# Attention kernel: the inverse softmax sums in the values' own PSUM bank, the bank given back behind the multiplication

## The chip, the core and the metric

The kernel runs on one core of a Trainium2 chip. The metric is device time in microseconds of one execution. PE is TensorE (matmuls), DVE is VectorE, ACT is ScalarE, POOL is GpSimd, SP is the queue that issues DMAs. SBUF is the working memory, PSUM the eight banks that PE writes.

## What is computed

A transformer layer on x of shape [4, 256, 512] in float32: attention with 32 query heads and 8 key/value heads of 16 dimensions, rotary embedding and a causal mask, a layer norm behind its residual, then a feed-forward part with a gated mixture of low-rank adapters and a second layer norm. The part that the change touches is the division in the softmax and the product with the values:

```
scores = jnp.einsum('bhqd,bhkd->bhqk', q, k) * scale
scores = jnp.where(causal, scores, jnp.finfo(scores.dtype).min)
attn = jax.nn.softmax(scores, axis=-1)
out = jnp.einsum('bhqk,bhkd->bhqd', attn, v)
out = out.transpose(0, 2, 1, 3).reshape(batch, seq_len, N_HEADS * HEAD_DIM)
return jnp.einsum('bso,do->bsd', out, w_o)
x = _layernorm(x + _L0_attn_ref(x, ...)); x = _layernorm(x + _L0_ffn_ref(x, ...))
```

## The kernel before

The work on attention is cut into 32 units (4 batches x 8 key/value heads, UNITS), each with the four query heads of one key/value head. Every engine runs its own hand-written queue, and they meet at semaphores. In step j, PE makes the scores of unit j (three tiles; DVE takes each tile's row maxima, L925), the transposed scores of unit j - 4 (L532, L534; ACT takes the exponential, L694, and POOL masks the diagonal blocks, L1272), and the product with the values of unit j - 5 (L554). Pieces of the dense work (projections, adapters, feed-forward; L410 to L412) lie between them by a table, PLAN. The order within a step on PE is: two transposed score tiles, two score tiles, the third transposed tile, the values, dense pieces, the third score tile, dense pieces. PE works on few free buffers: each score tile waits until the maximum of the tile two before it is taken, each transposed tile for the exponential two before.

The values go without division. v_one has a column of ones beside the 16 value columns, so the product holds the sum of the exponentials too. All of PE's output of two units, an even and an odd one, lies in one PSUM bank, o_ps (512 columns); the even unit's first matmul starts the bank anew. Call two such units pair n (units 2n and 2n + 1, n = 0 to 15). For pair n DVE does four things:

- read_values(n), L944: a transposition in blocks of 32 from the bank to o_turn in SBUF. It increments o_read
- normalize(n), L949: the reciprocal of the 16 sums per partition, from o_turn to o_inv, both in SBUF
- L951: the multiplication of o_turn by o_inv, broadcast over 16 columns, back into o_turn (256 columns)
- L956: a second transposition into attn. ACT rounds it to aT_hi (L703), POOL takes the rest as aT_lo (L1278), and these feed the output projection ("wo")

In step 2n + 6 read_values(n) stands on DVE behind the second maximum of the step (and a layer norm's sum and statistics, where there are any), and normalize(n) near the end of the step, behind the third maximum and everything else. PE's values of unit 2n + 2, the next even one, come in step 2n + 7. They wait for o_read (L549), that is for L944 of pair n. The last pairs follow a list of their own (from PLAN[33], and the calls at L1191 to L1195); the feed-forward task ("ffn", 3, 0) takes the bank over at the end (L422).

Of the kernel before, what the change touches and what calls it, by code (L numbers as in the profile page):

```python
# [6 lines left out]
F32 = mybir.dt.float32  # L7
# [3 lines left out]
ALU = mybir.AluOpType  # L11
# [3 lines left out]
P = 128  # L15
B, S, D = 4, 256, 512
NT = S // P
KC = D // P
G, R, DH = 8, 4, 16
# [13 lines left out]
QUAD = 2 * DH  # L33
UNITS = B * G
# [39 lines left out]
def build(nc, xT, x, wqkv, wo, wb, ag, bw, bbase, bthr, tab, out):  # L74
    ctx = ExitStack()
    with ctx:
        def sb(name, shape, dt):
            return ctx.enter_context(nc.sbuf_tensor(name, shape, dt))

        def sem(name):  # L80
            return ctx.enter_context(nc.semaphore(name))
# [23 lines left out]
        m_part = [sb(f"m_part{i}", [NT * GROUP * R, P], BF16) for i in range(2)]  # L105
        prob = sb("prob", [P, PROBS, PCOLS], F32)
        o_turn = sb("o_turn", [P, 2, S // QUAD, QUAD], F32)
        o_inv = sb("o_inv", [P, 2, S // QUAD], F32)
        attn = sb("attn", [P, 2, S], F32)
        aT_hi, aT_lo = (sb(n, [P, 2, PAIRS, S], F32R) for n in ("aT_hi", "aT_lo"))  # L110
        yT_hi, yT_lo = (sb(n, [P, NT, KC, P], F32R) for n in ("yT_hi", "yT_lo"))
# [33 lines left out]
        o_ps = ctx.enter_context(nc.psum_tensor("o_ps", [P, 512], F32))  # L145
# [18 lines left out]
        max_in = [sem(f"max_in{i}") for i in range(2)]  # L164
        score_full, score_free = sem("score_full"), sem("score_free")
        st_full, exp_done, masked = sem("st_full"), sem("exp_done"), sem("masked")
        pv_done, o_read, attn_done, attn_hi, attn_lo = sem("pv_done"), sem("o_read"), sem("attn_done"), sem("attn_hi"), sem("attn_lo")
        turn_hi = sem("turn_hi")
        stat_done, rstd_done, ln_done, yb_done = sem("stat_done"), sem("rstd_done"), sem("ln_done"), sem("yb_done")
        gate_act, gate_dve, hw_done = sem("gate_act"), sem("gate_dve"), sem("hw_done")  # L170
# [54 lines left out]
        def nth(task, kinds):  # L225

            return sum(t[0] in kinds for t in order[:order.index(task)])
# [21 lines left out]
        def last_user(task):  # L249

            users = [t for t in begun if banks[t] is banks[task]]
            i = users.index(task)
            return users[i - 1] if i else None
# [147 lines left out]
        def _(pe):  # L401
# [12 lines left out]
            def bank_free(task):  # L414

                owner = last_user(task)
                if task in after_maxima:
                    pe.wait_ge(score_free, 3 * UNITS)
                elif task in after_exps:
                    pe.wait_ge(exp_done, 3 * UNITS)  # L420
                elif task in after_values:
                    pe.wait_ge(o_read, UNITS // 2)  # L422
                elif owner is None:
                    pass
                elif owner[0] == "adapt":
                    pe.wait_ge(h_copied, owner[1] + 1)
                else:
                    pe.wait_ge(acc_free, nth(owner, EVAC) + 1)

            def dense_quarter(task, q):  # L430
# [4 lines left out]
                if q == 0:  # L435
                    bank_free(task)
# [101 lines left out]
            def values(u):  # L538

                b, g = divmod(u, G)  # L540
                odd = g % 2
                i = u % PROBS
                pe.wait_ge(masked, 2 * u + 2)
                if g == 0:
                    pe.wait_ge(v_step, b + 1)
                if u == 0:
                    pe.wait_ge(consts, 5)
                if not odd and u:
                    pe.wait_ge(o_read, u // 2)  # L549
                early = prob[:, i, 0:R * S].rearrange("p (r q) -> p r q", r=R)  # L550
                late = prob[:, i, R * S:PCOLS].rearrange("p (r q) -> p r q", r=R)
                for kb in range(NT):
                    for r in range(R):
                        last = pe.matmul(o_ps[QUAD * r:QUAD * (r + 1), odd * S + kb * P:(odd + 1) * S],  # L554
                                         v_one[:, b % V_RING, kb, g, :], (late if kb else early)[:, r, :],
                                         start=(not odd and kb == 0), stop=True, skip_group_check=True)
                last.then_inc(pv_done, 1)
# [51 lines left out]
            for j in range(STEPS):  # L609
                first, second, third = j < UNITS, 0 <= j - LAG_ST < UNITS, 0 <= j - LAG_PV < UNITS  # L610
                if second:
                    scores_t(j - LAG_ST, 0)
                    scores_t(j - LAG_ST, 1)
                if first:
                    scores(j, 0)
                    scores(j, 1)
                if second and first:
                    scores_t(j - LAG_ST, 2)
                if third:
                    values(j - LAG_PV)  # L620
                if second and not first:
                    scores_t(j - LAG_ST, 2)
                for task in turns(j, False):
                    if task[0] == "max":
                        turn(task)
                dense(j, False)
                if first:
                    scores(j, 2)
                dense(j, True)

            for word in PLAN[STEPS].rstrip(" |").split():
                name, _, q = word.partition(".")
                if name[0] == "S":
                    scores_t(int(name[1:]), int(q))
                elif name[0] == "V":
                    values(int(name[1:]))
                else:
                    task = KINDS[name[0]], int(name[1]), int(name[2])
                    if q:
                        dense_quarter(task, int(q))  # L640
                    else:
                        turn(task)
# [229 lines left out]
        def _(dve):  # L872
            links = [0]

            def link(ins):

                links[0] += 1
                ins.then_inc(dve_chain, 1)
                dve.wait_ge(dve_chain, links[0])
# [66 lines left out]
            def normalize(n):  # L946

                dve.wait_ge(o_read, n + 1)
                link(dve.reciprocal(o_inv[:, :, :], o_turn[:, :, :, DH]))  # L949
                o_norm = o_turn[:, 0, :, :]  # L950
                link(dve.tensor_tensor(o_norm.rearrange("p k (o d) -> p k o d", o=2), o_turn[:, :, :, 0:DH].rearrange("p o k d -> p k o d"),  # L951
                                       o_inv[:, :, :].rearrange("p o k -> p k o").unsqueeze(3).broadcast_to(
                                           [P, S // QUAD, 2, DH]), ALU.mult))
                if n >= 2:
                    dve.wait_ge(attn_lo, n - 1)
                dve.transpose(attn[:, n % 2, :], o_norm.rearrange("p k c -> p (k c)")).then_inc(attn_done, 1)  # L956
# [176 lines left out]
            for j in range(STEPS):  # L1133
# [8 lines left out]
                if j >= UNITS and (j - LAG_PV) % 2:  # L1142
                    read_values((j - LAG_PV) // 2)
                    normalize((j - LAG_PV) // 2)
# [30 lines left out]
                if 0 <= j - LAG_PV < UNITS and (j - LAG_PV) % 2 and j < UNITS:  # L1175
                    normalize((j - LAG_PV) // 2)
# [13 lines left out]
            turn(("yT", 2, 0))  # L1190
            read_values(14)  # L1191
            normalize(14)
            turn(("yT", 2, 1))
            read_values(15)
# [197 lines left out]
```

## Time and profile before

| | us |
|---|---|
| three runs | 220.96, 219.82, 220.77 (median 220.77) |
| profiled execution | 219.56 |
| its span, first to last instruction | 217.8 |
| PE busy | 206.2 (95%) |
| PE weight loads busy | 157.5 (72%) |
| DVE busy | 173.2 (80%) |
| ACT busy | 121.1 (56%) |
| POOL busy | 119.5 (55%) |
| granted TensorE clock | 0.999 of full speed |

Busy time is the sum of what an engine's instructions lasted. Matmuls are pipelined and their ends are modelled, so that PE's starts are surer than its ends. Times of POOL are rough. "L951" is a line of the kernel before. In lists in order of time, a bracket at the end of a row gives how long the engine was idle before it and what released it.

### The profile page before, as it was taken

To read this page: it belongs to the slowest core of one execution; us is meant where nothing else is said; L and a number is where in the kernel's file an instruction comes from. 1 tells how busy PE (TensorE), PEld (TensorE's weight loads), DVE (VectorE), ACT (ScalarE), POOL (GpSimd) and SP (SyncE) were. 2 spreads that over 40 slices of the span, in tenths; PEclk is the share of its full clock that TensorE was granted. 3 is DMA by queue.
4 is the path that set the end of the run, shared out by engine and by line. 5 is a ranking of instruction groups with operands and counts; after the bars stand their busy time and mean duration, and the time that the engine had idled before them with its cause. 6 is when DMAs were issued, how large, how long until landed. Compare 5 with 4: busy or idle time off the path is not lost.

```text
span 217.8 us, 5053 instructions
## 1 busy us (share of the span) xinstructions
PE 206.2 (95%) x1930; PEld 157.5 (72%) x1930; DVE 173.2 (80%) x355; ACT 121.1 (56%) x236; POOL 119.5 (55%) x181
## 2 busy tenths in 40 slices
PE   5999999999999998999999999999999979999990
PEld 5999989878677655677776666776666646878870
DVE  6798578989798998977878797869789685594584
ACT  4675616984967474557656344554744558324231
POOL 5000157896899676687865244574243669245042
PEclk9999999999999999999999999999999999999999
DMA  5937920774130955003003920202000030100114
GB/s 201 371 105 190 269 98 5 219 220 155 30 91 3 258 113 142 2 2 101 3 3 82 237 50 4 96 1 99 4 0 5 0 98 5 48 0 3 48 50 144
DMA packets 14824, 19.35 MB, mean 89 GB/s; under 512 B 2512, under 2 KB 8144, under 8 KB 14800
## 3 DMA queue, kind: packets, MB, share of 16 engines
q1 hardware_dynamic: 14224, 18.71, 29.3%
q10 hardware_dynamic: 576, 0.33, 0.5%
q8 instruction: 15, 0.25, 0.5%
q14 instruction: 9, 0.07, 0.1%
HBM read 8.93 MB, written 2.10 MB: 51 GB/s over the span
## 4 chain that ended last, share of the span: by engine, by line
PE 76%; DVE 11%; POOL 5%; issue 3%; ACT 3%; POOLq 0%; DVEq 0%
PE acc L410 11%; PE acc L412 9%; PE acc L411 9%; PE score L509 8%; PE o_ps L554 8%; PE score L512 5%; PE st L534 5%; DVE neg_max L925 3%; PE st L532 3%; PE score L598 2%; PE st L412 2%; PE st L411 2%; PE st L410 2%; DVE o_turn L951 2%; POOL prob L1272 2%
## 5 line engine op out<-in xcount | busy, mean ns | idle before, releaser
L925 DVE TENSOR_REDUCE neg_max<-score 128x2 f32<-128x512 f32 (+1 forms) x96 | 62.3, 675 | 17.1 <-PE score L512 16.6
L694 ACT ACTIVATE prob<-st 128x512 f32<-128x512 f32 x96 | 53.6, 594 | 32.3 <-PE st L534 30.2
L1272 POOL TENSOR_SCALAR_AFFINE_SELECT prob<-prob 128x512 f32<-128x512 f32 x64 | 41.0, 651 | 33.0 <-ACT prob L694 32.3
L509 PE MATMUL score<-k_aug,q_aug 96*128 96x128 bf16 (+1 forms) x256 | 43.9, 248 | 1.4 <-DVE neg_max L925 1.3
L512 PE MATMUL score<-mask_b,ident_b 128*128 128x128 bf16 x256 | 41.8, 219 | 0.0
L509 PEld LDWEIGHTS score<-k_aug,q_aug 96*128 96x128 bf16 x256 | 25.1, 98 | 10.1 <-DVE neg_max L925 3.2
L512 PEld LDWEIGHTS score<-mask_b,ident_b 128*128 128x128 bf16 x256 | 25.2, 98 | 3.4
L554 PE MATMUL o_ps<-prob,v_one 128*32 128x128 f32 (+1 forms) x512 | 27.2, 332 | 0.2 <-POOL prob L1272 0.2
L554 PEld LDWEIGHTS o_ps<-prob,v_one 128*32 128x32 f32 x512 | 13.4, 109 | 13.6 <-issue 7.5
L534 PE MATMUL st<-q_aug,k_aug 98*128 98x512 bf16 x64 | 19.4, 384 | 0.0
L1247 POOL TENSOR_TENSOR swapped<-swapped,tables 128x512 f32<-128x512 f32 (+1 forms) x8 | 8.6, 1072 | 15.6 <-ACT swapped L684 15.6
L1278 POOL TENSOR_TENSOR aT_lo<-attn,aT_hi 128x256 fp32r<-128x256 f32 x16 | 11.7, 733 | 8.2 <-ACT aT_hi L703 8.2
L532 PE MATMUL st<-q_aug,k_aug 98*128 98x512 bf16 x32 | 12.2, 382 | 1.7 <-ACT prob L694 1.5
L1285 POOL TENSOR_SCALAR var_eps<-mean_var 128x1 f32<-128x1 f32 x15 | 3.6, 241 | 16.1 <-DVE mean_var L991 15.5
L1251 POOL TENSOR_TENSOR qk<-roped_cos,swapped 128x512 f32<-128x512 f32 (+1 forms) x8 | 9.9, 1238 | 4.3 <-DVE roped_cos L910 3.8
L951 DVE TENSOR_TENSOR o_turn<-o_turn,o_inv 128x256 f32<-128x256 f32 x16 | 11.3, 703 | 0.5
L944 DVE STREAM_TRANSPOSE o_turn<-o_ps 128x512 f32<-128x512 f32 x16 | 11.1, 697 | 0.6 <-PE o_ps L554 0.4
L703 ACT ACTIVATE aT_hi<-attn 128x256 fp32r<-128x256 f32 x16 | 6.6, 413 | 8.7 <-DVE attn L956 8.5
L410 PE MATMUL acc<-wo_hi,aT_hi 128*128 128x512 f32 x24 | 11.3, 473 | 0.0
L1264 POOL TENSOR_TENSOR part<-qk,part 128x512 bf16<-128x512 f32 (+1 forms) x9 | 10.4, 1159 | 1.3 <-ACT part L766 1.3
L410 PE MATMUL acc<-xT_hi,wq_hi 128*128 128x256 f32 x36 | 11.0, 305 | 0.1
L1257 POOL TENSOR_TENSOR qk<-qk,part 128x512 f32<-128x512 f32 (+1 forms) x9 | 9.6, 1074 | 2.0 <-ACT part L762 2.0
(294 smaller groups left out, 544.6 us busy)
## 6 DMA issues: line engine op xcount, KB each, us to landing
q_aug<-part SPq DMA_DIRECT2D x21, 256.0 KB, 3.4
x_tok<-in_x SPq DMA_DIRECT2D x4, 512.0 KB, 3.9
xT_raw<-in_xT SPq DMA_DIRECT2D x3, 512.0 KB, 4.6
k_aug<-part SPq DMA_DIRECT2D x21, 64.0 KB, 3.1
raw<-in_wo SPq DMA_DIRECT2D x4, 256.0 KB, 4.9
raw<-in_wb SPq DMA_DIRECT2D x4, 256.0 KB, 3.6
out<-raw SPq DMA_DIRECT2D x4, 256.0 KB, 2.1
q_aug<-part SPq DMA_DIRECT2D x6, 128.0 KB, 2.4
```

The costliest lines, as they stand in the source:

```text
L410: pe.matmul(dst, a_hi, b_hi, start=first, stop=False)
L411: pe.matmul(dst, a_hi, b_lo, start=False, stop=False)
L412: return pe.matmul(dst, a_lo, b_hi, start=False, stop=last)
L509: pe.matmul(score[use % 2][:, i * width:(i + 1) * width], q[0:ROWS, R * g + r, t * P:(t + 1) * P], k[0:ROWS, g, 0:width], start=True, stop ...
L512: last = pe.matmul(score[use % 2][:, (i + 1) * width - P:(i + 1) * width], ident_b[:, :], mask_b[:, :], start=False, stop=True)
L532: last = pe.matmul(st[use % 2][:, :], k[:, g, P:S], q[:, R * g:R * g + R, P:S], start=True, stop=True)
L534: last = pe.matmul(st[use % 2][:, :], k[:, g, 0:P], q[:, R * g + 2 * n:R * g + 2 * n + 2, :], start=True, stop=True)
L554: last = pe.matmul(o_ps[QUAD * r:QUAD * (r + 1), odd * S + kb * P:(odd + 1) * S], v_one[:, b % V_RING, kb, g, :], (late if kb else early)[ ...
L694: act.activation(prob[:, i, n * 512:(n + 1) * 512], st[use % 2][:, :], ACT.Exp, scale=SCALE).then_inc(exp_done, 1)
L925: dve.tensor_reduce(neg_max[:, n % 2, at:at + heads, t], score[use % 2][:, :].rearrange("p (h k) -> p h k", h=heads), AX.X, ALU.max, negat ...
L951: link(dve.tensor_tensor(o_norm.rearrange("p k (o d) -> p k o d", o=2), o_turn[:, :, :, 0:DH].rearrange("p o k d -> p k o d"), o_inv[:, :, ...
L1272: pool.affine_select(out=v, in_=v, compare_op=ALU.is_ge, fill=0.0, base=0, pattern=[[0, R], [1, P]], channel_multiplier=-1).then_inc(maske ...
```

## The change

o_inv no longer is a tensor in SBUF: the reciprocals are written into the first 16 columns of o_ps, the bank that the transposition has just read. The multiplication takes them from there. So the bank is in use until the multiplication has ended; a new semaphore, o_free, is incremented by the multiplication, and PE's even value units and the task ("ffn", 3, 0) wait for it instead of o_read. DVE's own wait behind the multiplication is on o_free as well.

```diff
-        o_inv = sb("o_inv", [P, 2, S // QUAD], F32)
...
-        pv_done, o_read, attn_done, attn_hi, attn_lo = sem("pv_done"), sem("o_read"), sem("attn_done"), sem("attn_hi"), sem("attn_lo")
+        pv_done, o_read, o_free, attn_done, attn_hi, attn_lo = sem("pv_done"), sem("o_read"), sem("o_free"), sem("attn_done"), sem("attn_hi"), sem("attn_lo")
...
                 elif task in after_values:
-                    pe.wait_ge(o_read, UNITS // 2)
+                    pe.wait_ge(o_free, UNITS // 2)
...
                 if not odd and u:
-                    pe.wait_ge(o_read, u // 2)
+                    pe.wait_ge(o_free, u // 2)
...
                 dve.wait_ge(o_read, n + 1)
-                link(dve.reciprocal(o_inv[:, :, :], o_turn[:, :, :, DH]))
+                o_inv = o_ps[:, 0:2 * (S // QUAD)].rearrange("p (o k) -> p o k", o=2)
+                link(dve.reciprocal(o_inv, o_turn[:, :, :, DH]))
                 o_norm = o_turn[:, 0, :, :]
-                link(dve.tensor_tensor(o_norm.rearrange("p k (o d) -> p k o d", o=2), o_turn[:, :, :, 0:DH].rearrange("p o k d -> p k o d"),
-                                       o_inv[:, :, :].rearrange("p o k -> p k o").unsqueeze(3).broadcast_to(
-                                           [P, S // QUAD, 2, DH]), ALU.mult))
+                product = dve.tensor_tensor(o_norm.rearrange("p k (o d) -> p k o d", o=2), o_turn[:, :, :, 0:DH].rearrange("p o k d -> p k o d"),
+                                            o_inv.rearrange("p o k -> p k o").unsqueeze(3).broadcast_to([P, S // QUAD, 2, DH]), ALU.mult)
+                product.then_inc(o_free, 1)
+                dve.wait_ge(o_free, n + 1)
```

## Rows read from the trace of the kernel before

**Rows 1.** The page, part 4: chain that ended last, by engine
```profile
PE 76%; DVE 11%; POOL 5%; issue 3%; ACT 3%; POOLq 0%; DVEq 0%
```

**Rows 2.** Groups of DVE by form: busy us, mean ns | idle before
```profile
L951 DVE TENSOR_TENSOR o_turn<-o_turn,o_inv 128x256 f32<-128x256 f32 x16 | 11.3, 703 | 0.5
...
L910 DVE TENSOR_TENSOR roped_cos<-acc,tables 128x512 f32<-128x512 f32 x7 | 4.8, 679 | 2.3 <-ACT swapped L684 2.2
...
L949 DVE RECIPROCAL o_inv<-o_turn 128x16 f32<-128x16 f32 x16 | 3.8, 240 | 0.1
...
L910 DVE TENSOR_TENSOR roped_cos<-acc,tables 128x256 f32<-128x256 f32 x2 | 0.8, 420 | 0.3 <-ACT v_one L668 0.3
...
L1034 DVE RECIPROCAL w_inv<-w_sum 128x2 f32<-128x2 f32 x4 | 0.7, 166 | 0.1
```

**Rows 3.** In order of time (start us, us), around pair 8
```profile
126.19 0.42 DVE L951 TENSOR_TENSOR o_turn<-o_turn,o_inv 128x256 f32<-128x256 f32 x1
...
128.92 0.51 PE L410 MATMUL acc<-wb_hi,yT_hi 128*128 128x512 f32 x1 [0.19 <-DVE xT_raw L983]
```

**Rows 4.** The same view, around pair 3
```profile
80.07 0.86 PE L554 MATMUL o_ps<-prob,v_one 128*32 128x256 f32 x16
...
80.09 1.28 POOL L1251 TENSOR_TENSOR qk<-roped_cos,swapped 128x512 f32<-128x512 f32 x1 [0.34 <-DVE roped_cos L910]
80.14 1.51 DVE L951 TENSOR_TENSOR o_turn<-o_turn,o_inv 128x256 f32<-128x256 f32 x1
...
81.44 0.40 PE L412 MATMUL acc<-wo_hi,aT_lo 128*128 128x512 f32 x1
...
82.76 0.28 PE L509 MATMUL score<-k_aug,q_aug 96*128 96x256 bf16 x1 [0.93 <-DVE neg_max L925]
```

**Rows 5.** The same view, around pair 2
```profile
69.18 1.29 POOL L1247 TENSOR_TENSOR swapped<-swapped,tables 128x512 f32<-128x512 f32 x1
...
69.99 0.66 DVE L910 TENSOR_TENSOR roped_cos<-acc,tables 128x512 f32<-128x512 f32 x1
...
71.44 1.23 DVE L951 TENSOR_TENSOR o_turn<-o_turn,o_inv 128x256 f32<-128x256 f32 x1
...
71.46 0.86 PE L554 MATMUL o_ps<-prob,v_one 128*32 128x256 f32 x16
```

**Rows 6.** The same view, around pair 6
```profile
108.47 0.96 DVE L951 TENSOR_TENSOR o_turn<-o_turn,o_inv 128x256 f32<-128x256 f32 x1
...
108.58 0.86 PE L554 MATMUL o_ps<-prob,v_one 128*32 128x256 f32 x16
```

**Rows 7.** The same view, around pair 13
```profile
174.03 1.30 DVE L951 TENSOR_TENSOR o_turn<-o_turn,o_inv 128x256 f32<-128x256 f32 x1
...
176.81 0.39 PE L532 MATMUL st<-q_aug,k_aug 98*128 98x512 bf16 x1 [1.11 <-ACT prob L694]
...
177.31 1.23 POOL L1272 TENSOR_SCALAR_AFFINE_SELECT prob<-prob 128x512 f32<-128x512 f32 x2 [0.24 <-ACT prob L694]
```

**Rows 8.** The same view, around pair 14
```profile
183.59 1.41 POOL L1272 TENSOR_SCALAR_AFFINE_SELECT prob<-prob 128x512 f32<-128x512 f32 x2
183.61 0.89 DVE L951 TENSOR_TENSOR o_turn<-o_turn,o_inv 128x256 f32<-128x256 f32 x1
...
185.05 0.86 PE L554 MATMUL o_ps<-prob,v_one 128*32 128x256 f32 x16 [0.24 <-POOL prob L1272]
```

**Rows 9.** The same view, around pair 10
```profile
148.49 0.86 PE L554 MATMUL o_ps<-prob,v_one 128*32 128x256 f32 x16
...
149.45 0.42 DVE L951 TENSOR_TENSOR o_turn<-o_turn,o_inv 128x256 f32<-128x256 f32 x1
...
150.59 0.28 PE L412 MATMUL acc<-ag_hi,wq_hi 128*128 128x138 f32 x1
...
150.98 0.28 PE L509 MATMUL score<-k_aug,q_aug 96*128 96x256 bf16 x1
```

**Rows 10.** Waits: us in total, times, longest us
```profile
DVE neg_max L925 <- PE score L512: 16.6, 21, 1.6
```

## The prediction

> **What bounds the kernel now.** I first read the chain of work that ended last: three quarters of it is PE, about a ninth DVE [rows 1]. The table of the profile says the same: PE is busy for 206.2 of 217.8 us. So nearly every delay of a matmul is a delay of the end, and an earlier DVE instruction is worth something only where PE (or ACT or POOL, for PE) waits for it. I call the pass of DVE over one pair of value units pair n, n = 0 to 15. The change touches three instructions of each pair: the reciprocal (L949), the multiplication behind it (L951), and, on PE, the even value unit that next overwrites the bank (L554).
>
> Second view, the groups of DVE by form. The sixteen multiplications have one shape but a mean of 703 ns [rows 2]; undisturbed one takes 0.42 us [rows 3]. 11.3 us in all against 16 x 0.43 = 6.9: 4.4 us are lost somewhere. The order in time shows where. In pair 3 the multiplication starts 0.05 us after a POOL addition that reads SBUF (L1251), and ends 0.28 us after that one's end: 1.51 us [rows 4]. Pairs 2 and 6 are the same (1.23 and 0.96 us) [rows 5, 6], pair 13 too [rows 7], pair 14 behind a POOL mask [rows 8], pair 1 as well (1.10 us). All six lay across a POOL instruction that had begun before them. The other ten took 0.42 to 0.43 us. The multiplication has two inputs in SBUF. An operation with one input in PSUM and one in SBUF, the rope's L910, started amid a POOL multiplication and took 0.66 us, no more than the mean of its group, 679 ns [rows 2, 5].
>
> **The change part by part.**
>
> *The multiplication.* Its second input is now in PSUM, so by L910 it isn't blocked any more: 0.43 us each time, 0.42 to 0.43 for the same 256 columns in either placement. That saves 0.67, 0.80, 1.08, 0.53, 0.87 and 0.46 us of DVE in pairs 1, 2, 3, 6, 13 and 14.
>
> *The reciprocal* writes 16 columns to PSUM. No DVE instruction of this trace writes PSUM. Lower end: no dearer than now, 0.24 us [rows 2] (reading PSUM costs nothing over SBUF: L910 against L951). Upper end: the small reciprocal of 2 columns, nearly all of it fixed cost, lasts 0.166 us [rows 2]; if the other memory cost such a fixed part once more, 0.16 us per pair. I take nothing, since the only rows that compare the two memories show no difference, and keep 0.16 for the range.
>
> Here the Trainium skill speaks against the change. Its page VectorE: DVE Perf Modes, section "The TRN2 errata — SBUF-src ops pay a fixed extra latency per instruction", gives a DVE operation a fixed part of 58 cycles with an SBUF source and 120 with a PSUM source, so 62 cycles at 0.96 GHz, 0.065 us more for each multiplication, and the total below would by an estimate from that page be some 0.6 us higher. The rows disagree (0.42 us for the same columns either way).
>
> *The waits.* DVE's own wait behind the multiplication is on another semaphore, at the same place: nothing. The buffer o_inv in SBUF goes: nothing.
>
> *The even value unit* (and "ffn 3 0" far behind, with over 10 us to spare) now waits for the end of the multiplication rather than for the transposition out of the bank. Behind it on PE stand the rest of the values, the dense pieces and the third score tile; whoever waits for those comes later too. For each pair: new start = start of the multiplication + 0.43 + 0.05, the last being the time from one engine's end to the start of the other (POOL mask ends 185.00, values start 185.05 [rows 8]). The delay of the values:
> - pair 2: 71.44 + 0.48 = 71.92 against 71.46, 0.46 us [rows 5]
> - pair 6: 108.95 against 108.58, 0.37 us [rows 6]; pairs 7, 11 and 5 repeat it with 0.35, 0.34 and 0.20
> - pair 10: 149.45 + 0.48 = 149.93 against 148.49, 1.44 us [rows 9]. DVE has a layer norm's sum and statistics and a subtraction of a turned tile in front of the reciprocal there. Of this 0.28 was lost already: the third score tile could have followed 0.11 us behind the last dense matmul (150.59) and starts at 150.98, waiting for a maximum. Left: 1.16
> - pairs 8 and 12: the multiplication of pair 8 starts at 126.19 [rows 3], the values would start 0.16 us late, but PE waits anyway, until 128.92, for a DVE sum whose own inputs came before that delay [rows 3]; pair 12 repeats it: nothing
> - pairs 0, 4, 9: the multiplication ends 0.6 to 0.8 us before the values start: nothing
> Does DVE come later by as much as PE? Yes: it waits for PE's scores 21 times, 16.6 us in all [rows 10], at least once between any two pairs, so the distance of multiplication and values stays as it is and the delays add up. Losses: 0.46 + 0.37 + 0.35 + 0.34 + 0.20 + 1.16 = 2.88 us.
>
> *What comes back.* Pair 3: PE stood after the dense piece for 82.76 - (81.44 + 0.24) = 1.08 us (matmuls of 512 columns follow each other at 0.24) for a maximum behind the long multiplication [rows 4]. Now the maximum is ready at 81.68, but the values start at 80.62 instead of 80.07, so the tile starts 0.55 later than it could: gain 1.08 - 0.55 = 0.53. Pair 13: multiplication, transposition, aT_hi on ACT, exponential, third transposed score: PE waits 1.11 us at the end of that chain [rows 7]; 1.30 - 0.43 = 0.87 of it goes, and POOL and DVE, which go on from the same point, move with it. What is late next there is PE itself, which has only 0.24 left to wait. Pair 14: the values are 0.14 late but then wait for a mask of POOL until 185.05 anyway [rows 8]; that pair of masks took 1.41 us where an undisturbed pair takes 1.23 [rows 7], and the multiplication that disturbs it takes no port of POOL's now: gain 0.17, down to what the values in front leave. Pair 1: 0.12, a maximum that was just late. Gains: 0.53 + 0.87 + 0.17 + 0.12 = 1.69 us.
>
> Sum: +2.88 - 1.69 = **+1.2 us**. The profiled execution took 219.56 us (span 217.80), so 220.8 for it; the median of the runs shown is 220.77, 1.2 above the profiled one, so **222.0**.
>
> **The rivals.**
>
> *Price of the bank.* The reciprocal or the multiplication is dearer with PSUM, at the upper end 0.16 us. It counts at the seven pairs where the values wait (2, 3, 5, 6, 7, 10, 11) and where DVE is in the chain (1, 13, 14): 10 x 0.16 = 1.6, so +2.8, 223.6 us. From 0.05 us on it moves the end by more than half a microsecond. For it: no row shows a DVE write to PSUM. Against: reads show no price.
>
> *The lock stays.* The change doesn't free the multiplication from POOL. Then pairs 1, 2, 3, 6 and 14 delay the values by the long multiplication: 0.55 + 1.26 + 0.55 + 0.90 + 0.29, pair 13 gains nothing, the others lose 2.05 as above (0.35 + 0.34 + 0.20 + 1.16): +5.6, 226.4 us. Against: L910, whose group of seven has a mean no longer than that of an undisturbed one [rows 2, 5].
>
> *Not slower: DVE runs ahead.* The 4.4 us that DVE saves are not waited away at the next score but let the following reciprocal start earlier. From 0.5 us earlier on the values of all pairs but 10 start as before: 1.16 - 1.69 = -0.5, 220.2 us; only if pair 10's multiplication, too, came 1.4 us earlier would it be -1.7, 219.1. Against: the waits for scores between the pairs [rows 10]; for: long stretches in which DVE has no idle time (pairs 1 and 2).
>
> **How the numbers follow.** Chances: forecast 0.55, price of the bank 0.2, DVE ahead 0.2 (a quarter of it down to 219.1), lock stays 0.05. The range leaves out the lock and the last bit of DVE ahead: 220.1 to 223.7. A measurement of this kernel tells about 0.5% (1.1 us) from no change. The forecast, at +1.2, lies right at that bound: half of it, a little more, counts as slower. With the price and the lock: slower 0.54; same 0.40 (the rest of the forecast and most of DVE ahead); faster 0.06.
>
> **What would show it right or wrong.** In the changed kernel's profile the group of the multiplication should have a mean near 430 ns with a largest near that, and the reciprocal 0.24 us; PE rows of the values should name DVE's multiplication as what they waited for, at seven pairs, with pair 10 the longest at about 1.4 us; the waits for the maximum near pair 3 and for the exponential near pair 13 should be shorter by 0.5 and 0.9. The forecast is wrong if the reciprocal or multiplication grows, if the multiplication keeps its long cases, or if the start of the multiplication moves against the start of the values from what it was.

## The result and the profile after

The changed kernel takes 221.94 us in the median of seven runs (221.57 to 222.78), the kernel before 220.77 (219.60 to 221.36) beside it. The ratio is 1.0075, with a 95% interval of 1.005 to 1.010: 0.75% slower, some 1.7 us (1.1 to 2.2). The profiled execution took 221.91 us.

The page of the changed kernel, its first lines and the chain of work that ended last:

```profile
span 220.2 us, 5053 instructions
...
PE 206.4 (94%) x1930; PEld 158.3 (72%) x1930; DVE 169.7 (77%) x355; ACT 121.0 (55%) x236; POOL 118.3 (54%) x181
...
PE 67%; DVE 18%; issue 5%; ACT 3%; SPq 2%; DMA 2%; POOL 1%; POOLq 0%; DVEq 0%
```

PE is as busy as before (206.4 against 206.2 us) in a span 2.4 us longer: what was added is waiting. DVE is busy for 3.5 us less, and its share of the chain is 18% where it was 11% [rows 1], the sign of an engine that is now waited for. The groups of DVE by form (columns as in rows 2):

```profile
L951 DVE TENSOR_TENSOR o_turn<-o_turn,o_ps 128x256 f32<-128x256 f32 x16 | 6.7, 422 | 0.5
...
L883 DVE SCALAR_TENSOR_TENSOR wb_lo<-raw,wb_hi 128x512 fp32r<-128x512 f32 x4 | 4.2, 1046 | 0.0
L949 DVE RECIPROCAL o_ps<-o_turn 128x16 f32<-128x16 f32 x16 | 4.0, 248 | 0.1
```

The multiplication is down from 703 ns to 422; its longest is 423. The reciprocal has gone from 240 to 248 ns, so the price of writing PSUM is 8 ns. The third line is a surprise, to which I come below. The waits (us in total, times, longest):

```profile
DVE neg_max L924 <- PE score L511: 22.2, 24, 1.7
...
PE o_ps L553 <- DVE o_turn L951: 4.7, 10, 1.5
```

The second of these lines had no counterpart before: ten even value units wait for the multiplication, 4.7 us in all: those of pairs 2, 3, 5, 6, 7, 10 and 11, as forecast, and of pairs 8, 12 and 14. DVE's own wait for scores has grown from 16.6 us to 22.2 [rows 10], because PE, held up, brings them later.

Now the places, in order of time. Around pair 2, to set beside [rows 5]:

```profile
71.77 0.42 DVE L951 TENSOR_TENSOR o_turn<-o_turn,o_ps 128x256 f32<-128x256 f32 x1
...
72.34 0.86 PE L553 MATMUL o_ps<-prob,v_one 128*32 128x256 f32 x16 [0.68 <-DVE o_turn L951]
```

and around pair 3, to set beside [rows 4]:

```profile
80.92 1.28 POOL L1252 TENSOR_TENSOR qk<-roped_cos,swapped 128x512 f32<-128x512 f32 x1 [0.34 <-DVE roped_cos L909]
80.98 0.42 DVE L951 TENSOR_TENSOR o_turn<-o_turn,o_ps 128x256 f32<-128x256 f32 x1
...
81.55 0.86 PE L553 MATMUL o_ps<-prob,v_one 128*32 128x256 f32 x16 [0.58 <-DVE o_turn L951]
...
82.91 0.40 PE L411 MATMUL acc<-wo_hi,aT_lo 128*128 128x512 f32 x1
...
83.15 0.29 PE L508 MATMUL score<-k_aug,q_aug 96*128 96x256 bf16 x1
```

POOL's addition still begins ahead of the multiplication and lies across it, but the multiplication takes 0.42 us where it took 1.51. The values start 0.57 us behind the multiplication's start in both, which is 0.15 behind its end, not 0.05. In pair 3 the third score tile follows the last dense matmul at once, where PE had stood for a maximum. Around pair 10, to set beside [rows 9]:

```profile
151.10 0.42 DVE L951 TENSOR_TENSOR o_turn<-o_turn,o_ps 128x256 f32<-128x256 f32 x1
...
151.67 0.86 PE L553 MATMUL o_ps<-prob,v_one 128*32 128x256 f32 x16 [1.47 <-DVE o_turn L951]
...
153.75 0.27 PE L411 MATMUL acc<-ag_hi,wq_hi 128*128 128x138 f32 x1
...
153.86 0.28 PE L508 MATMUL score<-k_aug,q_aug 96*128 96x256 bf16 x1
```

PE stands 1.47 us. Around pairs 13 and 14, to set beside [rows 7, 8]:

```profile
177.39 0.42 DVE L951 TENSOR_TENSOR o_turn<-o_turn,o_ps 128x256 f32<-128x256 f32 x1
...
179.28 0.39 PE L531 MATMUL st<-q_aug,k_aug 98*128 98x512 bf16 x1 [0.24 <-ACT prob L693]
```

```profile
186.05 1.23 POOL L1273 TENSOR_SCALAR_AFFINE_SELECT prob<-prob 128x512 f32<-128x512 f32 x2
...
186.10 0.42 DVE L951 TENSOR_TENSOR o_turn<-o_turn,o_ps 128x256 f32<-128x256 f32 x1
...
186.67 1.52 PE L553 MATMUL o_ps<-prob,v_one 128*32 128x256 f32 x32 [0.16 <-DVE o_turn L951]
```

Pair 13's chain now leaves PE a wait of 0.24 us in place of 1.11. In pair 14 the masks take 1.23 us, and both value units run as one stretch of 32 matmuls.

How much each pair costs can be read from the two traces: the start of the multiplication of pair n + 1 after, minus before, less the same for pair n, shows what pair n has added. (What the two executions differ by before pair 1, 0.2 us here and up to 2.2 in others, is not the change's: there PE waits for weights and for ACT.)

| pair | forecast | measured |
|---|---|---|
| 1 | -0.12 | +0.13 |
| 2 | +0.46 | +0.51 |
| 3 | -0.53 | -0.43 |
| 4, 9 | 0 | -0.02, -0.01 |
| 5 | +0.20 | +0.30 |
| 6 | +0.37 | +0.46 |
| 7 | +0.35 | +0.48 |
| 8, 12 | 0 | +0.03, +0.01 |
| 10 | +1.16 | +1.25 |
| 11 | +0.34 | +0.45 |
| 13 | -0.87 | -0.87 |
| 14 | -0.17 | -0.20 |
| sum | +1.19 | +2.09 |

### The profile page after: what moved, and what is told of

The parts are those of the page before. It is cut to its first block, busy times and chain, and to the rows that moved or that the text cites. A ratio compares the mean times of both kernels' runs of the same rounds, so it can differ in the third digit from the quotient of the medians.

```text
span 220.2 us, 5053 instructions
## 1 busy us (share of the span) xinstructions
PE 206.4 (94%) x1930; PEld 158.3 (72%) x1930; DVE 169.7 (77%) x355; ACT 121.0 (55%) x236; POOL 118.3 (54%) x181
## 4 chain that ended last, share of the span: by engine, by line
PE 67%; DVE 18%; issue 5%; ACT 3%; SPq 2%; DMA 2%; POOL 1%; POOLq 0%; DVEq 0%
PE o_ps L553 10%; PE acc L409 9%; PE acc L411 7%; PE acc L410 7%; PE score L508 6%; DVE neg_max L924 5%; PE score L511 4%; PE st L533 3%; PE score L597 2%; DVE o_turn L951 2%; DMA raw<-in_wb 2%; PE st L411 2%; PE st L410 2%; DVE o_turn L943 2%; PE st L409 2%
## 5 line engine op out<-in xcount | busy, mean ns | idle before, releaser
L924 DVE TENSOR_REDUCE neg_max<-score 128x2 f32<-128x512 f32 (+1 forms) x96 | 62.3, 675 | 22.8 <-PE score L511 22.2
L1273 POOL TENSOR_SCALAR_AFFINE_SELECT prob<-prob 128x512 f32<-128x512 f32 x64 | 40.1, 637 | 35.7 <-ACT prob L693 34.9
L553 PEld LDWEIGHTS o_ps<-prob,v_one 128*32 128x32 f32 x512 | 14.3, 109 | 17.8 <-issue 12.8
L734 ACT ACTIVATE raw<-raw,shift,rstd 128x512 f32<-128x512 f32 x8 | 6.5, 812 | 6.8 <-POOL shift L1288 6.8
L410 PE MATMUL acc<-xT_lo,wq_hi 128*128 128x256 f32 x36 | 10.0, 279 | 0.0
```

The source lines that it names most:

```text
L410: pe.matmul(dst, a_hi, b_lo, start=False, stop=False)
L924: dve.tensor_reduce(neg_max[:, n % 2, at:at + heads, t], score[use % 2][:, :].rearrange("p (h k) -> p h k", h=heads), AX.X, ALU.max, negat ...
L1273: pool.affine_select(out=v, in_=v, compare_op=ALU.is_ge, fill=0.0, base=0, pattern=[[0, R], [1, P]], channel_multiplier=-1).then_inc(maske ...
```

## The experiments

In all kernels the shifts between pairs are read as in this table, against the trace of the kernel before. Where I give a sum of shifts, it runs from pair 1 to pair 15.

**The wait alone.** The bank is given back behind the multiplication, the inverse sums stay in SBUF:

```diff
-                    pe.wait_ge(o_read, u // 2)
+                    pe.wait_ge(o_free, u // 2)
...
                 link(dve.reciprocal(o_inv[:, :, :], o_turn[:, :, :, DH]))
...
+                product.then_inc(o_free, 1)
+                dve.wait_ge(o_free, n + 1)
```

> The wait alone: PE's even value units wait for the end of the multiplication, but the inverse sums stay in SBUF, so both inputs of the multiplication are in SBUF as before. Theory (the wait costs what the values are late, and the bank in PSUM is what frees the multiplication of POOL): the six long multiplications of 0.9 to 1.5 us stay, values start 0.15 us behind the end of each, as in the changed kernel; from the rows of the kernel before that is 0.65 + 1.36 + 0.65 + 0.29 + 1.0 + 0.45 + 1.24 + 0.44 + 0.39 us over pairs 1, 2, 3, 5, 6, 7, 10, 11 and 14, +6.5 us, about 227.3 us. Rival (the multiplication is shorter for another reason than the place of its input, such as the new timing): the long cases go here too and the time is near the changed kernel's, about 222. On the 0.15 us between the end of the multiplication and the values: if it belongs to the input in PSUM it is 0.05 us here, if to PE's start behind a semaphore it is 0.15 here too.

228.27 us, ratio 1.033 (1.028 to 1.039); the profiled execution took 225.92 us. The shifts are 0.65, 1.32, 0.61, 0.30, 0.99, 0.44, 1.22, 0.46 and 0.20 for pairs 1, 2, 3, 5, 6, 7, 10, 11 and 14, 6.24 in all with the small rest: the theory's list within 0.04 us up to pair 11, and 0.2 less than allowed for pair 14. In order of time around pair 3:

```profile
82.24 1.49 DVE L951 TENSOR_TENSOR o_turn<-o_turn,o_inv 128x256 f32<-128x256 f32 x1
...
83.88 0.86 PE L554 MATMUL o_ps<-prob,v_one 128*32 128x256 f32 x16 [1.64 <-DVE o_turn L951]
```

The long multiplication is there with the new wait and the old place of its input, and gone with the new place: it is the place that frees it. The values start at 83.88, 0.15 us behind 82.24 + 1.49 = 83.73, so the 0.15 isn't PSUM's. This kernel is also the rival "the lock stays", priced at +5.6 with 0.05 for the release.

The three executions that were only timed took 228.14 to 228.90 us, some 2.2 to 3.0 more than the profiled one, from which the shifts are read. Their mean granted clock is 0.989 to 0.990 and that of the profiled one 0.998; of the 65 executions of the kernel before beside the experiments none is below 0.992. An estimate: 3.4 us at half of the clock take 1.7 / 228 = 0.007 off the mean. So a stretch like the one described next probably lies in each of the three; no trace shows where, and the cost of the wait alone is the 6.24 us, not the ratio's 7.3.

**Pair 10 alone, and all but pair 10.** A tuple names the pairs whose inverse sums go into the bank; for the others PE waits for o_read as before:

```diff
+IN_BANK = (10,)
...
+                    if u // 2 - 1 in IN_BANK:
+                        pe.wait_ge(o_free, kept(u // 2 - 1))
+                    else:
+                        pe.wait_ge(o_read, u // 2)
...
+                inverse = o_ps[:, 0:2 * (S // QUAD)].rearrange("p (o k) -> p o k", o=2) if n in IN_BANK else o_inv[:, :, :]
```

> One part alone: pair 10 keeps its inverse sums in the bank and gives the bank back behind the multiplication, all other pairs are as before. Theory (each late start of values adds its own amount): values of unit 22 start 1.5 us later, 0.28 of it was lost already, so +1.25 us against before, a ratio of 1.0055 to 1.006. Rival (the delays are not additive, and the loss is spread over all sixteen pairs or lies outside the pairs): under 0.5 us.

> The changed kernel with pair 10 undone (its inverse sums in SBUF, the bank given back behind the transposition). Theory: 1.25 us less than the changed kernel, about 220.7 us, a ratio to before of 1.000 to 1.003. Rival (with pair 10 relieved the next pairs stall instead, because DVE is then late against PE): the changed kernel's 221.9, ratio 1.005.

Pair 10 alone: 222.50 us, ratio 1.0076 (1.0038 to 1.0113); all but pair 10: 221.10, ratio 1.0036 (1.0008 to 1.0065). In the traces all pairs of the first but 10 shift by 0.03 us or less, and in the second pair 10 shifts by 0.01, the rest as in the changed kernel, 0.86 in all. In the traces, then, delays add up and stay where they are made; with pair 10 relieved no other pair stalls more. The timed runs don't show this: 0.76% and 0.36% make 1.12%, the changed kernel has 0.75%, and the interval of the second (0.08% to 0.65%) holds the theory's value and the rival's 0.5% alike. And in the profiled execution of the first, pair 10 cost 2.82 us and not 1.25. The reason shows in the granted clock (busy time of PE, PEld, DVE, ACT, POOL by stretch, then PEclk, DMA share, GB/s):

```profile
146.00:150.00 4.00, 3.94 (x46) 3.15 (x47) 3.30 (x7) 2.04 (x4) 2.52 (x3) 1.00 0.03 10
150.00:154.00 4.00, 2.54 (x34) 1.88 (x32) 3.66 (x8) 2.38 (x5) 1.97 (x5) 0.99 0.15 58
154.00:158.00 4.00, 4.00 (x22) 2.90 (x22) 0.69 (x1) 0.34 (x1) 1.00 (x2) 0.58 0.19 69
158.00:162.00 4.00, 4.00 (x41) 2.44 (x39) 3.37 (x9) 2.57 (x10) 1.27 (x2) 1.00 0.01 3
```

Around 154 us the granted clock falls from 2.4 GHz to 1.2 GHz for 3.4 us; the mean of the third stretch is 0.58. The adapter matmuls there, in order of time:

```profile
151.72 0.42 DVE L961 TENSOR_TENSOR o_turn<-o_turn,o_ps 128x256 f32<-128x256 f32 x1
...
152.28 0.86 PE L563 MATMUL o_ps<-prob,v_one 128*32 128x256 f32 x16 [1.46 <-DVE o_turn L961]
...
153.35 0.27 PE L417 MATMUL acc<-ag_hi,wq_hi 128*128 128x138 f32 x1
...
153.69 0.27 PE L417 MATMUL acc<-ag_hi,wq_hi 128*128 128x138 f32 x1
...
154.08 0.42 PE L417 MATMUL acc<-ag_hi,wq_hi 128*128 128x138 f32 x1
...
154.72 0.41 PE L417 MATMUL acc<-ag_hi,wq_hi 128*128 128x138 f32 x1
```

Before the wait PE had been busy almost without a break (3.94 of the first 4 us); it then stood 1.46 us, ran on at full clock for 1.6 us, and then slowly: three matmuls in 0.34 us (153.35 to 153.69) became three in 0.64 (154.08 to 154.72).

**The same two again, for the clock.** Each is one execution.

> The changed kernel once more, for a second profiled execution. In two of the four profiled executions in which PE stood 1.4 to 1.5 us for pair 10's multiplication the granted clock fell to 1.2 GHz for 3.4 us about 1 to 3 us behind that wait, and the pairs behind it came 1.3 us later than the waits explain. Theory (this lower clock follows the long wait in some executions): here it falls behind pair 10 or nowhere between the pairs; where it falls, 1.3 us more lie between pairs 10 and 11. Rival (it has nothing to do with pair 10): it shows at other places, or in kernels without the wait.

> The kernel in which only pair 10 gives the bank back behind the multiplication, once more, for a second profiled execution. Theory (the wait alone costs 1.25 us, the lower clock behind it comes on top in some executions): from pair 10 to pair 11 the shift against the kernel before is 1.25 us with the full clock, or 2.6 to 2.8 with 3.4 us at 1.2 GHz. Rival: a value between or beyond.

The changed kernel took 224.68 us this time: the clock fell for 3.4 us at the same place, and pair 10 cost 2.84 us. Pair 10 alone took 221.44 us with the clock full (same view of the stretches):

```profile
148.00:154.00 6.00, 4.53 (x50) 3.49 (x48) 4.63 (x10) 2.69 (x5) 2.96 (x6) 1.00 0.25 90
154.00:160.00 6.00, 6.00 (x62) 3.84 (x65) 4.55 (x16) 3.93 (x11) 1.28 (x3) 1.00 0.01 3
```

and pair 10 cost 1.24 us. So the wait is 1.25 us, and the lower clock puts 1.6 on top in some executions. Of six profiled executions with the long wait at pair 10 three had it, each time behind that pair; the kernel with the wait alone didn't, though it stood 1.64 us at pair 3 as well. Of seven executions without a wait for the multiplication at pair 10 none had it while PE had work, the kernel before among them. (Behind PE's last matmuls, where it costs nothing, the clock falls in the kernel before too: 0.81 in its stretch from 216 to 218 us.) What decides whether it comes, these runs don't show, and three of six against none of seven suggest that the wait brings it on, no more.

**Four pairs alone.** IN_BANK = (1, 3, 13, 14).

> Only the four pairs whose shorter multiplication PE or a chain of ACT and POOL had waited for (1, 3, 13, 14) keep the inverse in the bank; all other pairs are as before. Theory: pair 1 nothing (0.12 late, 0.15 saved), pair 3 -0.44, pair 13 -0.87, pair 14 -0.1 us, in all -1.4 us: about 219.4 us, a ratio of 0.9936. Rival (what comes back there is taken up by the next wait): ratio 0.998 to 1.002.

219.01 us, ratio 0.9938 (0.9913 to 0.9962), faster than both. Pair 3 shifts by -0.44, pair 13 by -0.88, pair 14 by -0.19, pair 1 by +0.12; -1.35 in all. So what the shorter multiplications give back at pairs 3, 13 and 14 remains when the pairs that only lose are left as they were. Pair 1 lost here as well; the three others without it were not run.

**POOL's part in the long multiplication.** In the kernel before, one bias addition of POOL is exchanged for a memset, so that the bias of that tile is left out:

```diff
+                if (b, t) == (2, 0):
+                    pool.memset(s_of(b, t), 1.0).then_inc(yb_done, 1)
```

> The kernel before, except that POOL's bias addition of tile (2, 0), which reads SBUF and under which the multiplication of pair 13 took 1.30 us, is a memset of the same tile: it writes and reads nothing. That one bias addition is left out of the computation. Theory (the multiplication, with two inputs in SBUF, waits for a POOL instruction that reads SBUF): pair 13's multiplication takes 0.42 us, and the 0.87 us at the end of its chain go: ratio 0.996. Rival 1 (any POOL instruction beside it slows it): over 0.6 us still. Rival 2 (POOL has nothing to do with it): 1.3 us still, ratio 1.000.

219.37 us, ratio 0.997 (0.995 to 0.999). Around pair 13:

```profile
173.78 0.53 POOL L1293 MEMSET raw<- 128x512 f32 x1
...
174.07 0.42 DVE L951 TENSOR_TENSOR o_turn<-o_turn,o_inv 128x256 f32<-128x256 f32 x1
...
175.96 0.39 PE L532 MATMUL st<-q_aug,k_aug 98*128 98x512 bf16 x1 [0.22 <-ACT prob L694]
```

The multiplication begins within the memset and takes 0.42 us, and PE's wait falls to 0.22. All other pairs shift by 0.04 or less, pair 13 by -0.89. It was the POOL instruction, and the one that only writes doesn't hold the multiplication up. That its reading is what did is the theory's account, and this fits it; the memset is also another operation, and this is one place. (The memset is also shorter, 0.53 us against 1.29, but the multiplication starts 0.24 us before its end and does not wait that long.)

**The order of PE's two waits.**

```diff
+                if not odd and u:
+                    pe.wait_ge(o_free, u // 2)
                 pe.wait_ge(masked, 2 * u + 2)
...
-                if not odd and u:
-                    pe.wait_ge(o_free, u // 2)
```

> The changed kernel with PE's wait for the bank put in front of its wait for the mask, in place of behind it. In the changed kernel and with the wait alone the values start 0.15 us behind the end of the multiplication, with either memory for the inverse, where a maximum's end releases a score tile in 0.05. Theory A (the second of two waits costs PE an extra step): with the order turned the values start 0.05 to 0.08 us behind the end, 8 places gain up to 0.1 each, about 0.8 us less than the changed kernel, ratio 1.004. Theory B (it is the fixed time of a release of these matmuls): 0.15 stays, ratio 1.0075 as the changed kernel.

222.35 us, ratio 1.0090 (1.0062 to 1.0117): the whole says nothing of a gain, and theory A's 1.004 lies outside of the interval. The trace does. Around pair 10:

```profile
150.44 0.42 DVE L951 TENSOR_TENSOR o_turn<-o_turn,o_ps 128x256 f32<-128x256 f32 x1
...
150.92 0.86 PE L553 MATMUL o_ps<-prob,v_one 128*32 128x256 f32 x16 [1.38 <-DVE o_turn L951]
```

The values start 0.48 us behind the multiplication's start at every pair that waits, 0.57 in all kernels with the other order: theory A, 0.09 us per wait. From pair 1 to pair 10 the shift is 0.74 us, in the changed kernel's first profile 1.45; the 0.71 between them are these 0.09 at each waiting pair and some 0.2 of another origin (the last section). Behind pair 10 the lower clock then took 1.6 us of this execution. That the timed runs show no gain I can't settle with this number of them.

**The multiplication earlier.** In the changed kernel normalize moves up:

```diff
                 if first:
                     maximum(j, 2)
+                if 0 <= j - LAG_PV < UNITS and (j - LAG_PV) % 2 and first:
+                    normalize((j - LAG_PV) // 2)
...
-                if 0 <= j - LAG_PV < UNITS and (j - LAG_PV) % 2 and j < UNITS:
-                    normalize((j - LAG_PV) // 2)
```

> The changed kernel with normalize moved from the end of DVE's step to right behind the third maximum, in steps 6 to 30 (pairs 0 to 12; 13 to 15 stay). If the loss is the late multiplication and nothing else, then no value unit of pairs 0 to 12 waits for the bank. Theory: the gains of pairs 1, 3, 13 and 14 stay (0.15 + 1.08 + 0.87 + 0.2 = 2.3 us, pair 3 now whole), pair 10 loses about 0.8 in another place, since the subtraction of the turned tile (L968), on which PE's adapter piece waits, comes 1.1 us later: -1.5 us, ratio 0.993, about 218.9 us. Rival (what DVE does behind the third maximum is wanted by PE as urgently in most pairs, the wait only changes its name): ratio 1.00 or over.

220.23 us, ratio 1.0002 (0.9985 to 1.0019). The theory fell short here. Up to pair 12 the values follow the multiplication at 0.57 us only at pairs 3, 8 and 12, at over 1 us at all others, and pairs 3 and 13 gain 0.85 and 0.88 us (shifts here are read at the transposition out of the bank, as the multiplication itself was moved). But pair 10 loses 0.81, as foreseen, since PE's adapter piece waits for DVE's subtraction:

```profile
147.81 0.42 DVE L951 TENSOR_TENSOR o_turn<-o_turn,o_ps 128x256 f32<-128x256 f32 x1
...
148.96 0.86 PE L553 MATMUL o_ps<-prob,v_one 128*32 128x256 f32 x16
...
150.15 0.66 DVE L968 TENSOR_TENSOR wq_hi<-turn,wq_hi 128x512 fp32r<-128x512 f32 x1
...
150.86 0.33 PE L409 MATMUL acc<-ag_hi,wq_hi 128*128 128x138 f32 x1 [1.04 <-DVE wq_hi L968]
```

Pair 5 loses 0.34: the layer norm's sum (L984) begins 1.1 us later in its step, ACT's next exponential stands behind the norm, and a transposed score of PE waits 0.34 us for it. And pairs 7 and 11 lose 0.53 and 0.52, a loss that I had not foreseen. All shifts together come to 0.00. Around pair 7:

```profile
117.75 1.32 POOL L1273 TENSOR_SCALAR_AFFINE_SELECT prob<-prob 128x512 f32<-128x512 f32 x2 [2.32 <-ACT prob L693]
...
117.83 0.61 DVE L1018 TENSOR_TENSOR gate_w<-gate_e,gate_r 128x16 f32<-128x16 f32 x1
...
118.48 0.63 DVE L1023 TENSOR_TENSOR gate_w<-gate_w,gate_t 128x16 f32<-128x16 f32 x1
...
119.05 0.73 POOL L1279 TENSOR_TENSOR aT_lo<-attn,aT_hi 128x256 fp32r<-128x256 f32 x1
119.14 0.67 DVE L1025 TENSOR_SCALAR gate_w<-gate_w 128x16 f32<-128x16 f32 x1
...
119.73 1.27 DVE L924 TENSOR_REDUCE neg_max<-score 128x4 f32<-128x512 f32 x2
...
120.46 0.28 PE L508 MATMUL score<-k_aug,q_aug 96*128 96x256 bf16 x1 [0.35 <-DVE neg_max L924]
```

The gate's three small operations now lie under POOL's masks and its subtraction aT_lo and take 0.61, 0.63 and 0.67 us; in the kernel before they ran ahead of the masks and took 0.17 each. The maximum behind them is late, and PE waits for it. The rival was nearer the truth: in a part of the pairs the wait changes its name, and in two of them what was blocked by POOL is only exchanged for something else.

**The best of the parts.** The four pairs of above, and pair 3 alone normalized early; then the order of the waits on top.

```diff
+IN_BANK = (1, 3, 13, 14)
+EARLY = (3,)
...
+                if (j - LAG_PV) % 2 and (j - LAG_PV) // 2 in EARLY:
+                    normalize((j - LAG_PV) // 2)
```

> As the kernel with pairs 1, 3, 13 and 14 in the bank, and for pair 3 normalize stands right behind the third maximum. Theory: pair 3's multiplication then ends before PE has the values to start, and all of the 1.08 us that PE stood behind it come back instead of 0.44: 0.6 us less than that kernel, ratio 0.991, about 218.4. Rival (the rope's multiplication, now 1.1 us later, holds PE or POOL up): ratio 0.994 or over.

> The kernel with pairs 1, 3, 13 and 14 in the bank and pair 3 normalized early, and PE's wait for the bank in front of its wait for the mask. Theory: the order of the waits matters only where the values wait for the multiplication, which of these pairs is 1 and 14, 0.09 us each, and less where something else ends last: 0 to 0.15 us less than without it, ratio 0.991 to 0.994. Rival (the order of the waits also speeds up or delays units that wait for the mask): outside of that.

218.64 us, ratio 0.9933 (0.9905 to 0.9960), and 218.03 us, ratio 0.9890 (0.9850 to 0.9929). The first cannot be told from the kernel with the four pairs by its ratio; in the trace pair 3's step is 0.86 us shorter than before, where I expected 1.08 and the kernel with the four pairs has 0.44, since the values still waited 0.57 us from the multiplication's start. The second shifts by -2.07 us in all, the largest gain of this study, 1.1% below the kernel before. Its traces differ from the first's (-1.82) by 0.25 us, where I had allowed at most 0.15, and its ratio is below the range that I gave. All of the 0.25 is at pair 1, -0.13 against +0.12, of which the order of the waits explains 0.09; the last section has the rest.

## Why the prediction came out as it did

The forecast was 222.0 us and the median is 221.94, but the agreement of these two hides a sum that was 0.9 us short: the traces differ by +2.09 from pair 1 to pair 15 where the sum had +1.19. The ratio, +1.7 us, lies between. That the median was met is in part luck. The profiled execution of the kernel before was 1.2 us faster than its median, and the forecast added this distance to the changed kernel; there it is 0.03 (221.91 and 221.94). From profile to profile the change is +2.35 us, 0.20 before pair 1 and 2.09 behind it. Point by point:

- **The multiplication freed of POOL.** Right in mechanism and size: 0.42 us in all sixteen pairs, shown by the wait alone (the same wait, the input in SBUF, long cases as before) and by POOL's memset.
- **The reciprocal in PSUM** was put at nothing, with 0.16 us as the upper end: it is 8 ns. The rival "price of the bank" is out. So is the estimate from the Trainium skill's page VectorE: DVE Perf Modes, section "The TRN2 errata — SBUF-src ops pay a fixed extra latency per instruction": the multiplication takes 422 ns with an input in PSUM and 424 to 426 undisturbed with both in SBUF, where that table would have it 0.065 us longer.
- **The delay of the values.** Right in its places: each of the pairs 2, 5, 6, 7, 10 and 11 lost time, pairs 4, 8, 9 and 12 nothing. The term that was mis-sized is "+ 0.05, the time from one engine's end to the start of the other", taken from POOL's masks and the odd value units. It measured 0.15, since the even units' wait for the bank is the second of two. That is 0.10 us at each of seven pairs, 0.7 of the 0.9. The sign "at seven pairs" came as ten: at pairs 8 and 12 PE waits later anyway, as forecast, and pair 14 gains all the same.
- **What comes back.** Pairs 3, 13 and 14 gave 0.43, 0.87 and 0.20 against 0.53, 0.87 and 0.17. Pair 1 gave nothing and lost 0.13. The term "Pair 1: 0.12" failed: the maximum did come in time, but the new timing put another instruction behind POOL, below.
- **Delays add up.** Right: pair 10 alone and all but pair 10 split the loss, in the traces, as the sum does. The reason given for it is too wide at one end: in the kernel before DVE waits for a score between any two pairs up to pair 12, but the last such wait is at 160.76 us, and from pair 12 on (166.41) there is none. The losses all lie ahead of that. "DVE ahead", the rival on the faster side, is out: in the kernel with the four pairs, pairs 4 to 12 keep the distance of multiplication and values of the kernel before to 0.01 us, after all that DVE saved at pairs 1 and 3.
- **The lower clock** behind pair 10's wait was in no step. The profiled execution that gave the table had none.

## What to carry to other kernels

Price a freed instruction and the wait that frees it place by place: here the multiplication got shorter at six of sixteen places, three of them (3, 13 and 14) gave time back, and six (2, 5, 6, 7, 10 and 11) only lost by the wait. When a buffer is given back later, read the distance between the last use and the next writer's start at each place first, and where the writer would come too late, take the place only if more comes back there than the delay: pair 3's values come 0.64 us later against the multiplication (from 0.07 us ahead of its start to 0.57 behind it), and the pair still gains 0.43. A time from one engine's end to another's start should be read at an instruction with the same waits in the same order as the one to be priced.

## What the runs showed of the hardware that I had not expected

- **Behind a wait of 1.5 us on PE another 1.6 can be lost.** In three of six profiled executions with that wait the granted clock fell to 1.2 GHz for 3.4 us shortly behind it. With a wait of 1.04 us at the same place (the kernel with the early multiplication) it did not, in one execution.
- **The order of two waits matters.** 0.09 us for the same two conditions, when the one that ends last stands second.
- **A DVE instruction 0.1 us later can take 1 us longer.** The gate's operations above are one case. Another is the third line of the groups, 1046 ns against 799. In the kernel before, DVE's subtraction wb_lo, with both inputs in SBUF, begins 0.11 us ahead of POOL's next subtraction (in order of time):

```profile
65.64 0.70 DVE L884 SCALAR_TENSOR_TENSOR wb_lo<-raw,wb_hi 128x512 fp32r<-128x512 f32 x1
65.75 2.24 POOL L1264 TENSOR_TENSOR part<-qk,part 128x512 bf16<-128x512 f32 x2
```

and in the changed kernel 0.02 us behind it:

```profile
65.77 2.23 POOL L1265 TENSOR_TENSOR part<-qk,part 128x512 bf16<-128x512 f32 x2
65.79 1.68 DVE L883 SCALAR_TENSOR_TENSOR wb_lo<-raw,wb_hi 128x512 fp32r<-128x512 f32 x1
```

It takes 1.68 us, and pair 2 comes 0.2 us later. This is in every kernel in which pair 1's values start 0.57 us behind the multiplication's start, and in neither of the two with 0.48. The Trainium skill says it of such a pair of instructions, in SBUF — State Buffer, section "Who interferes with whom": "Issue order, not op shape, decides who blocks." By that rule the traces agree: 0.70 us when DVE was first, 1.68 when POOL was.
